# Expert tiles: where TensorE transposes the next tile's tokens

## What was changed

In `tile` of TensorE the call `tokens(t + 1)` stands in the loop over the pairs, ahead of the fourth `gate_up`, and no longer behind the loop. The first tile (`opening_tile`) and the programs of the other engines are the same.

```diff
                 t = pe.snap(done)
                 pe.wait_ge(glo_ok, t + 1)
                 for ic in range(IC):
+                    if ic == IC - 1:
+                        tokens(t + 1)
                     gate_up(t, par, ic)
                 if load_count:
                     tiles.load_next(e + 1)
-                tokens(t + 1)
                 pe.wait_ge(ya_ok, t + 1)
                 pe.wait_ge(yd_ok, t + 1)
                 for ic in range(IC):
                     down(t, par, ic)
```

## The computation

```python
x = hidden_states.reshape(-1, h)                 # 4096 x 256
probs = softmax(x @ router_w.T)
w = _top_p_weights(probs, 0.9)                   # experts kept per token
for e in range(8):
    g = silu(x @ gate_w[e].T)                    # 256 -> 512
    u = x @ up_w[e].T
    y = g * u @ down_w[e].T                      # 512 -> 256
    out = out + y * w[:, e:e + 1]
```

## Where the time went without the edit

| | |
|---|---|
| median of 3 runs | 728.93 us (727.97 to 729.03) |
| profiled execution, its own time | 728.76 us |
| its span | 726.9 us |
| busy: PE / PEld / DVE / ACT / POOL | 96% / 90% / 68% / 58% / 49% |
| chain that ended last | PE 90%, DVE 5%, issue 2%, ACT 1% |
| PE busy from 440 to 540 us | 100.00 of 100.00 us, granted clock 1.00 |
| from one gT_lo to the next, shortest and longest tile behind 300 us | 8.61 and 8.93 us |

### Its profile

One profiled execution on the slowest core, in us unless ns is written; L12 is line 12 of the kernel. 1 busy time (PEld: TensorE's weight loads), 2 busy tenths in 40 slices (PEclk: granted clock), 3 DMA queues, 4 the chain that ended last, 5 costly groups with the idle time before them and its releaser, 6 DMA issues.

```text
span 726.9 us, 19061 instructions
## 1 busy us (share of the span) xinstructions
PE 699.5 (96%) x6664; PEld 653.3 (90%) x6665; DVE 493.7 (68%) x1135; ACT 421.7 (58%) x999; POOL 354.1 (49%) x297
## 2 busy tenths in 40 slices
PE   8989999999999988999999999999999999999992
PEld 7768888888888867999999999999999999999992
DVE  5798898988988876656557557556656656657551
ACT  4756667666666626556556556556545556556551
POOL 3073331423334334555655565555656565556652
PEclk9999999999999989999999999999999999999997
DMA  4412130312214221635535445434534535533342
GB/s 147 146 31 60 60 116 12 105 58 59 82 34 134 56 73 36 157 65 108 105 59 118 89 64 120 88 62 104 103 59 102 102 64 104 102 66 59 59 59 28
DMA packets 51290, 59.13 MB, mean 81 GB/s; under 512 B 9280, under 2 KB 47680, under 8 KB 51264
## 3 DMA queue, kind: packets, MB, share of 16 engines
q0 software_dynamic: 19200, 26.64, 22.4%
q1 hardware_dynamic: 32064, 32.16, 14.9%
HBM read 37.15 MB, written 21.63 MB: 81 GB/s over the span
## 4 chain that ended last, share of the span: by engine, by line
PE 90%; DVE 5%; issue 2%; ACT 1%; DMA 0%; POOL 0%; DVEq 0%; ACTq 0%; POOLq 0%
PE A L1200 12%; PE A L1201 11%; PE A L1202 11%; PE ring L1200 10%; PE ring L1201 10%; PE ring L1202 10%; PE ring L1275 4%; PE ring L1248 3%; PE S L1200 3%; PE S L1202 3%; PE S L1201 3%; PE A L1472 3%; PE S L1248 1%; PE ring L1258 1%; PE A L1342 1%
## 5 line engine op out<-in xcount | busy, mean ns | idle before, releaser
L469 POOL DMA_INDIRECT out<-ybuf,s_idx x98 | 158.5, 1617 | 77.7 <-DVE ybuf L1112 60.6
L459 POOL DMA_INDIRECT xg<-gather_table,g_idx x98 | 98.8, 1008 | 107.7 <-ACT g_idx L710 92.4
L1138 DVE TENSOR_TENSOR h_lo<-h,h_hi 128x256 fp32r<-128x256 f32 x196 | 83.4, 425 | 81.6 <-ACT h_hi L742 81.5
L742 ACT ACTIVATE h_hi<-h 128x256 fp32r<-128x256 f32 x196 | 81.9, 418 | 65.5 <-DVE h L1134 62.6
L1200 PE MATMUL ring<-w_hi,h_hi 128*128 128x256 f32 x392 | 114.0, 291 | 1.6 <-DVE h_lo L1138 1.4
L1200 PE MATMUL A<-gT_hi,w_hi 128*128 128x256 f32 x392 | 109.4, 279 | 0.3 <-DVE gT_lo L1100 0.3
L1201 PE MATMUL ring<-w_lo,h_hi 128*128 128x256 f32 x392 | 109.3, 279 | 0.0
L1202 PE MATMUL ring<-w_hi,h_lo 128*128 128x256 f32 x392 | 109.3, 279 | 0.0
L1201 PE MATMUL A<-gT_lo,w_hi 128*128 128x256 f32 x392 | 109.1, 278 | 0.0
L1202 PE MATMUL A<-gT_hi,w_lo 128*128 128x256 f32 x392 | 109.1, 278 | 0.0
L1200 PEld LDWEIGHTS ring<-w_hi,h_hi 128*128 128x128 f32 x392 | 73.7, 188 | 2.6 <-DVE h_lo L1138 2.2
(11 more groups left out here) (257 smaller groups left out, 1995.4 us busy)
## 6 DMA issues: line engine op xcount, KB each, us to landing
w_raw<-wffn SPq DMA_DIRECT2D x72, 192.0 KB
xa<-x SPq DMA_DIRECT2D x8, 512.0 KB, 4.6
gather_table<-xna SPq DMA_DIRECT2D x8, 512.0 KB, 3.1
xr<-x SPq DMA_DIRECT2D x8, 512.0 KB, 4.4
out<-yout SPq DMA_DIRECT2D x8, 512.0 KB, 3.2
out<-ybuf,s_idx POOLq DMA_INDIRECT x100, 3.9
xg<-gather_table,g_idx POOLq DMA_INDIRECT x98
w_raw<-wqk_nat SPq DMA_DIRECT2D x1, 512.0 KB, 4.8
```

Of the source, the lines that this page charges most:

```text
L459: pool.indirect_dma_start(out=xg[:, sub, :], out_offset=None, in_=table, in_offset=bass.IndirectOffsetOnAxis(ap=g_idx[:, sub:sub + 1], axi ...
L469: pool.indirect_dma_start(out=out, out_offset=bass.IndirectOffsetOnAxis(ap=s_idx[:, sub:sub + 1], axis=0), in_=ybuf[:, sub, :], in_offset= ...
L742: a.activation(h_hi[:, ic, :], h[:, ic, :], ACT.Copy).then_inc(hhi_ok, 1)
L1138: v.tensor_tensor(h_lo[:, ic, :], h[:, ic, :], h_hi[:, ic, :].bitcast(F32), ALU.subtract).then_inc(hlo_ok, 1)
```

## Timing with the edit

Change in run time: +0.93%.

The kernel after takes 735.85 us (median of 4 runs, 734.83 to 736.35), the kernel before 728.87 us in the same session: a ratio of 1.0093, with a 95% interval of 1.0078 to 1.0108. It is slower by 7.0 us. The span of the profiled execution went from 726.9 to 734.4 us.

What follows compares the result with a forecast made beforehand. TensorE was taken to bound the expert tiles; 0.44 + 0.08 less slack of 0.45 or 0.36 loses 0.07 or 0.16 us a tile, about 0.11 over 48 tiles, 5.3 us on 728.9: 733.8 us, 8 in 10 between 729 and 738.5.

Steps and rivals of the forecast that it cites:

- Nothing is removed on the engine that bounds: TensorE in the expert tiles: the four transposes keep their 0.44 us, only ahead of the fourth pair, so nothing is saved.
- The two other engines' work is 0.44 us late, and gT_lo with it: ScalarE and VectorE, fourth pair: silu, h, h_hi, h_lo end 0.44 us later against the down products; next tile's gT_lo likewise.
- 0.08 us from the end of gT_lo to the load: Head of the next tile: a weight load closely following gT_lo starts 0.08 us after it, read at 271.71 to 271.79.
- h_lo waits within the same loss: Fourth pair's h_lo: some 0.05 us more slack than gT_lo's loss, so its wait adds nothing.
- The gather has room: Gathered tokens for the next tile: their traffic ends over a microsecond before the transposes' new place.
- The strongest way to the other side: TensorE between tiles: short pauses keep the faster rhythm, 47 tiles gain up to 0.18 us each, 726 us; chance of faster 0.12.
- The rival, that transposes between two pairs cost TensorE by themselves: TensorE around the fourth pair, posed with the experiments: 732 to 736 us with two transposes there, 729 with only gT_lo late; no chance given.

## Afterwards

### Why the prediction was right, and where its size fell short

**The main cause of the measured outcome.** The four transposes used to hide 0.44 us of ScalarE's and VectorE's work on the fourth pair. Ahead of the pair they no longer do, so gT_lo, for which TensorE waits at the head of the next tile, ends 0.44 us later against the products. The slack, from the end of gT_lo to the first weight load of the next tile, was 0.35 to 0.45 us, and that load needs 0.13 us behind gT_lo, so every tile now loses 0.1 to 0.2 us: its mean went from 8.800 to 8.967 us, and that makes up the 7.0 us (728.9 to 735.9 us). It is shown from both sides. With the old order and gT_lo alone taken 0.45 us late, the kernel lost the same, 7.2 us. With the new order and gT_lo half as wide, 5.3 of the 7.0 us came back, by an estimate 3 to 4 of them from the wait and the rest from a faster rhythm of TensorE in that execution (43% of its products' rows in the slow rhythm, against 60%).

**"Nothing is removed on the engine that bounds": right.** The transposes take their 0.44 us in the new place as in the old one. TensorE was the bound, so there was nothing to gain, only slack to lose.

**"The two other engines' work is 0.44 us late, and gT_lo with it": right.** Against the last down product of a tile, h_lo of the fourth pair and gT_lo both ended 0.44 us later than before, and the distance from the end of gT_lo to the load was 0.13 us in nearly all tiles: the load now waits for it.

**The term that was mis-sized: 0.08 us from the end of gT_lo to the load; it is 0.13.** The 0.08 was read at the first expert tile, where gT_lo ended at 271.71 and the load started at 271.79. The number is right for that place and wrong for the others. In this execution the load also came in turn behind the products ahead of it, so it need not have waited; but in the kernel after the same load sat idle, for 0.97 us, and started just as soon:

```profile
269.66 0.69 DVE L1100 TENSOR_TENSOR gT_lo<-A,gT_hi 128x512 fp32r<-128x512 f32 x1
...
270.41 0.19 PEld L1200 LDWEIGHTS A<-gT_hi,w_hi 128*128 128x128 f32 x1 [0.97 <-issue]
```

The tiles that lose the time are those of the loop, and the first of them that waited, already in the trace of before, say 0.13 and 0.12:

```profile
288.35 0.68 DVE L1100 TENSOR_TENSOR gT_lo<-A,gT_hi 128x512 fp32r<-128x512 f32 x1
...
289.16 0.19 PEld L1200 LDWEIGHTS A<-gT_hi,w_hi 128*128 128x128 f32 x1 [0.50 <-issue]
...
298.70 0.69 DVE L1100 TENSOR_TENSOR gT_lo<-A,gT_hi 128x512 fp32r<-128x512 f32 x1
...
299.51 0.19 PEld L1200 LDWEIGHTS A<-gT_hi,w_hi 128*128 128x128 f32 x1
```

The prediction took 0.44 us of delay, added this distance and took off the slack of 0.45 us (slow rhythm, a product every 0.117 us) or 0.36 us (fast rhythm, every 0.113 us). With 0.13 the same sum gives 0.12 us in the slow rhythm and 0.21 in the fast one (predicted 0.07 and 0.16, measured 0.1 and 0.2), and 48 tiles lose 0.05 us more each: 2.4 us on top of the predicted 4.9 (733.8 less 728.9) makes 7.3 beside the measured 7.0. That it comes so close has some luck in it, for the sum has no term for the 0.6 us at the turns of the outermost loop. The Trainium skill (Perfetto Trace Analysis, "DVE / Act Engine Instruction") has the profiler's end of a VectorE instruction at the acknowledged write, and the semaphore becomes visible only after that. The 0.13 us, and 0.05 us behind h_lo, agree with it.

**What the prediction left out: TensorE's own program behind h_lo.** At the entry and the two turns of the outermost loop (over pairs of experts) the load came 0.07 and twice 0.3 us later than gT_lo asked. At the turns it stood 1.16 us behind the end of the fourth pair's h_lo, with gT_lo ready 0.41 us ahead of it in the kernel after, and 0.68 us ahead with gT_lo half as wide. Before the change h_lo ended 1.20 us ahead of these loads, which was just enough.

**"h_lo waits within the same loss": right.** In the fast rhythm the fourth group of down products waits 0.07 us for h_lo, but the wait for gT_lo is counted from gT_lo's own end, so it swallows that. With gT_lo half as wide the wait for h_lo shows alone, in 36 of 45 tiles and with 2.4 us in all.

**"The gather has room": right in most tiles, wrong in three.** The prediction said over a microsecond. The new place is 1.4 us earlier in the tile. Before, the gathered tokens had landed 2.4 us or more ahead of the transposes in 44 of 48 tiles, but only 0.2, 0.6 and 1.2 us ahead in the first of the loop, in one in the middle and in the last. In these three the transposes now wait for them: 1.2 us at 294 us, 0.2 at 456 and 0.1 at 716. The longest of the three costs nothing, as that tile takes 10.35 us either way: before, TensorE spent 1.1 us of it waiting for h_lo.

**The strongest way to the other side, pauses that keep TensorE in its faster rhythm: did not happen.** The share of slow stretches was 60% before and 57% after, and the mean distance of two products 0.1160 and 0.1159 us. The pauses of 0.1 to 0.2 us in every tile did not bring the faster rhythm. With gT_lo half as wide, and pauses of another size and place, the share was 43%, so that other pauses can shift it isn't excluded.

**The rival, that transposes between two pairs cost TensorE by themselves: fell.** With two of the four there the kernel took 728.36 us beside 728.48 (ratio 0.9982 to 1.0004), some 1 us of it helped by the rhythm, and with gT_lo delayed in the old order the loss of 7.2 us came without any transpose moved.

### What to carry to other kernels

Filler work on the bounding engine hides the latency of whatever was issued before it; moving it ahead of its last producer changes no busy time and still costs, once the shift plus the wake-up is more than the slack (here 0.44 + 0.13 against 0.35 to 0.45 us). So measure the slack of every wait behind the moved piece, not only the first consumer: here the binding wait was at the head of the next tile. Take the wake-up from the very wait that will bind, at a moment when the consumer was idle: one tensor's two waits differed here, 0.07 us ahead of the loop and 0.13 us in it. And count the engine's own program as a consumer too: a loop's turn stands behind the last wait ahead of it, and a later signal can uncover it.

### What the runs showed that was not expected

- A stalled matmul is recorded as busy: 0.38 us in place of 0.28. TensorE lost 7.5 us in the span and its busy time rose by 4.7 us. The Trainium skill (Perfetto Trace Analysis, "Tensor Engine Instruction (MATMUL, LD_WEIGHTS)") says that matmul ends are estimated by the profiler, and that a matmul's start is when it begins to prefetch; the trace agrees in that the true delay is only seen at the next matmul (0.22 us after it) and at the weight load.
- TensorE has two rhythms for the same products, one each 0.113 and one each 0.117 us, at a granted clock of 1.00 (the 2.4 GHz level) from 310 to 710 us, and changes between them within a tile. It is worth 0.3 us a tile (8.62 and 8.92). The share of the slower one was 43 to 60% in the six profiled executions. It isn't chance from one execution to the next: with gT_lo in four pieces, where nothing waited, the lengths of the tiles followed those of the kernel before nearly all within 0.01 us. No run here tells what sets it, so this stays open.
- The wake-up differs with the place: 0.05 us from h_lo to the load of the down group, 0.07 us from gT_lo to the load in the first expert tile, 0.13 us from gT_lo to the load at the head of a tile in the loop. In the loop the trace has a register instruction of TensorE's program (L1478, 0.04 us long) that starts 0.04 us behind the end of gT_lo, between the wait and the load; that this is the reason was not tried.
